# Four waits of a quantised gated feed-forward kernel: the sigmoid products' barrier, rounding of weights, high and low halves, and the third output group

**Profiler page.** How to read it: one execution, slowest core, us unless ns; L and a number is a source line. 1 busy time by engine, 2 the same in 40 slices (tenths; PEclk the granted TensorE clock), 3 DMA queues, 4 the chain that set the end, 5 groups by cost and what they waited for, 6 DMA issues and landing times.

```text
span 398.5 us, 6226 instructions
## 1 busy us (share of the span) xinstructions
PE 346.2 (87%) x1754; PEld 285.0 (72%) x1754; DVE 330.8 (83%) x700; ACT 263.0 (66%) x339; POOL 223.4 (56%) x400
## 2 busy tenths in 40 slices
PE   8979967999999999999999989999999971005997
PEld 7657744768898989989898977777677650003897
DVE  4588558975999999999999989765689899979894
ACT  3655687866576565666656544555467899999650
POOL 2656885897466473847465023222195568992462
PEclk9998999999999999999999999999999996555999
DMA  6998993955353443535332005100000000000022
GB/s 173 341 398 301 326 314 118 315 161 212 112 202 111 151 168 117 201 106 187 132 127 84 3 2 160 51 2 0 1 2 0 1 0 1 0 0 2 0 108 105
DMA packets 19850, 47.77 MB, mean 120 GB/s; under 512 B 2787, under 2 KB 8934, under 8 KB 17254
## 3 DMA queue, kind: packets, MB, share of 16 engines
q1 hardware_dynamic: 18342, 47.16, 33.8%
q10 hardware_dynamic: 1472, 0.20, 0.3%
HBM read 33.10 MB, written 12.58 MB: 115 GB/s over the span
## 4 chain that ended last, share of the span: by engine, by line
PE 59%; DVE 15%; POOL 8%; issue 6%; DMA 6%; ACT 5%; ACTq 0%; DVEq 0%; SPq 0%; POOLq 0%
PE ps L378 57%; DVE S L755 3%; DMA wscr<-wst 2%; POOL XCh L1542 2%; POOL wst L1545 2%; DMA wdr<-n_L_cond_skill_down_dram 2%; DVE O_i L752 1%; PE ps L375 1%; DMA bsr<-in_L_cond_Bs_dram 1%; DVE G L746 1%; ACT U L1307 1%; POOL C_i L1542 1%; ACT ps L1307 1%; DVE Hl L746 1%; DVE HbS L746 1%
## 5 line engine op out<-in xcount | busy, mean ns | idle before, releaser
L1626 POOL CAST xg<-XT 128x64 fp32r x264 | 81.3, 356 | 52.6 <-DVE Hl L746 25.5
L378 PE MATMUL ps<-xg,Wr 128*128 128x384 f32 (+1 forms) x480 | 98.6, 354 | 0.3 <-issue 0.3
L378 PEld LDWEIGHTS ps<-xg,Wr 128*128 128x128 f32 x480 | 85.8, 188 | 7.5 <-issue 0.6
L1307 ACT ACTIVATE Hh<-HbS 128x512 fp32r<-128x512 f32 (+2 forms) x72 | 56.5, 785 | 46.2 <-DVE HbS L746 45.9
L746 DVE TENSOR_TENSOR HbS<-Gb,ps 128x512 f32<-128x512 f32 (+2 forms) x72 | 63.2, 878 | 21.7 <-PE ps L378 18.6
L1307 ACT ACTIVATE Gb<-ps 128x512 f32<-128x512 f32 (+2 forms) x72 | 54.1, 751 | 30.5 <-PE ps L378 28.7
L746 DVE TENSOR_TENSOR Hl<-HbS,Hh 128x768 fp32r<-128x768 f32 (+2 forms) x57 | 55.2, 969 | 2.3 <-ACT Hh L1307 1.8
L752 DVE SCALAR_TENSOR_TENSOR C<-ps,Wt,C 128x32 f32 x264 | 52.4, 279 | 2.9 <-PE ps L378 2.6
L378 PE MATMUL ps<-XT,SHh 128*128 128x512 f32 x128 | 45.7, 398 | 0.8 <-DVE XT L746 0.4
L1545 POOL TENSOR_TENSOR Hl<-HbS,Hh 128x512 fp32r<-128x512 f32 x15 | 19.7, 1316 | 47.0 <-ACT Hh L1307 46.9
L1307 ACT ACTIVATE ps<-G,S 128x1024 int32<-128x1024 f32 (+1 forms) x29 | 35.6, 1250 | 6.7 <-DVE O_i L752 5.7
(11 more groups left out here) (222 smaller groups left out, 675.7 us busy)
## 6 DMA issues: line engine op xcount, KB each, us to landing
Wr<-wscr SPq DMA_DIRECT2D x20, 1024.0 KB, 4.8
wscr<-wst SPq DMA_DIRECT2D x16, 512.0 KB, 5.9
stg<-n_L_cond_skill_gate_dram SPq DMA_DIRECT2D x8, 256.0 KB, 7.6
stg<-in_L_cond_skill_up_dram SPq DMA_DIRECT2D x8, 256.0 KB, 7.9
wdr<-n_L_cond_skill_down_dram SPq DMA_DIRECT2D x8, 256.0 KB, 5.8
xscr<-X SPq DMA_DIRECT2D x8, 256.0 KB, 6.1
X<-xscr SPq DMA_DIRECT2D x8, 256.0 KB, 4.3
out_dram<-X SPq DMA_DIRECT2D x7, 256.0 KB, 2.0
```

The costliest lines, as they stand in the source:

```text
L378: return e.matmul(o_, l, r, start=start, stop=stop, skip_group_check=True)
L1307: return e.activation(o_, i_, func, **kw)
L1626: last = e.tensor_copy(xg[:, i % XR, :, T * s:T * s + T].rearrange("p a t -> p a t"), XT[:, :, :, bass.ds(regs[s - a_], 1)].rearrange("p a ...
```

**Starting point.**

| what | value |
|---|---|
| time before, median of 3 runs | 400.63 us (400.24 to 400.95) |
| span of the profiled execution | 398.5 us |
| TensorE busy | 346.2 us (87%) |
| VectorE busy | 330.8 us (83%) |
| ScalarE busy | 263.0 us (66%) |
| GpSimd busy | 223.4 us (56%) |
| chain that ended last, by engine | TensorE 59%, VectorE 15%, GpSimd 8% |

**Task.**

```python
def act_qdq(x):
    qmax = 2.0 ** (ACT_BITS - 1) - 1.0
    scale = jnp.maximum(jnp.max(jnp.abs(x)) / qmax, 1e-12)
    return jnp.clip(jnp.round(x / scale), -qmax - 1.0, qmax) * scale
...
out = out + _gemma_mlp(x, shared_gate, shared_up, shared_down)
...
x = act_qdq(x)
up = act_qdq(x @ lpbq_dequant(w_up).T)
gate = act_qdq(x @ lpbq_dequant(w_gate).T)
sig = fixed_qdq_u16(jax.nn.sigmoid(gate))
gate = act_qdq(gate * sig)
o = act_qdq(gate * up)
return o @ lpbq_dequant(w_down).T
```

**Modification.** Small steps: `I2` is made by a tensor_scalar instead of a tensor_tensor; the first of the twelve pieces is scaled and multiplied in two halves; TensorE gets five matmuls without use ahead of the transpose of that barrier. Weights: the two multiplications and the rounding of `WQ` go from VectorE (units 13 to 15) to GpSimd (after the low halves of units 12, 14 and 16). `shared_down` waits for the high half first and for the low half only ahead of its third matmul. The low half of unit 30 stands ahead of the product of unit 31 in VectorE's order, and the maximum of group 6 one unit later. The third output group is cut in halves for VectorE and GpSimd.

```diff
-        LARGEST = {10: 0, 12: 1, 14: 2, 18: 3, 22: 4, 26: 5, 30: 6, 33: 7}
+        LARGEST = {10: 0, 12: 1, 14: 2, 18: 3, 22: 4, 26: 5, 31: 6, 33: 7}
...
-        PARTS = [(0, 1, 2, 3, 4), (0, 2, 4)] + 6 * [(0, 4)]
+        PARTS = [(0, 1, 2, 3, 4), (0, 2, 4), (0, 2, 4)] + 5 * [(0, 4)]
...
-                w.wait_ge(*low_at(m))
+                w.wait_ge(a_shh, m + 1)
...
                 mm(BY[k], SD[:, 0, ws], Hh[:, m % 4, :], q == 0, False)
                 mm(BY[k], SD[:, 1, ws], Hh[:, m % 4, :], False, False)
+                w.wait_ge(*low_at(m))
                 mm(BY[k], SD[:, 0, ws], Hl[:, m % 4, :], False, q == 3).then_inc(p_sd, 1)
...
-                    w.wait_ge(d_bits, 6)
+                    w.wait_ge(k_bits, 3)
...
+            w.wait_ge(d_my, 10)
+            busy(5, bank[7], WFh[:, 0, :], WFh[:, 0:4, :].rearrange("p k c -> p (k c)"))
             turn_max(4, bank[7], col(MX2))
...
             for n in range(HK, 34):
+                if n == 31:
+                    shared_low(30)
                 if HK + 2 <= n < 32:
                     shared_hidden(n)
-                if HK + 1 < n <= 32 and not on_pool(n - 1):
+                if HK + 1 < n <= 32 and n != 31 and not on_pool(n - 1):
                     shared_low(n - 1)
...
-                if n == 13:
-                    w.wait_ge(d_bits, 3)
-                    tt(w9, w9, wide(S[:, 104:140]), MUL).then_inc(d_bits, 1)
-                if n == 14:
-                    w.wait_ge(d_bits, 4)
-                    ts(WQ[:, :, :], WQ[:, :, :], RM, RM, ADD, SUB).then_inc(d_bits, 1)
-                if n == 15:
-                    w.wait_ge(d_bits, 5)
-                    tt(w9, w9, wide(Sb), MUL).then_inc(d_bits, 1)
...
-            tt(col(I2), col(I2), col(SGQ), MUL).then_inc(d_sc, 1)
+            ts(col(I2), col(I2), col(SGQ), None, MUL).then_inc(d_sc, 1)
...
+            def product(p, h, m):
+                w.wait_ge(a_yq, p + 1 + (h != "a"))
+                return e.tensor_tensor_reduce(
+                    out=unread[:, p % 2, HALF[h]], in0=sloti(p % 3)[:, HALF[h]], in1=UA[:, p, HALF[h]], scale=1.0, scalar=0.0,
+                    op0=MUL, op1=ALU.max, accum_out=S[:, m:m + 1])
+
             for p in range(12):
-                w.wait_ge(a_yq, p + 1)
                 w.wait_ge(a_ua, nth(ACT_ORDER, f"A{p}"))
                 if p >= 2:
-                    w.wait_ge(d_o, p - 1)
...
+                    w.wait_ge(d_o, p)
+                if p == 0:
+                    product(0, "a", OM - 1).then_inc(d_o, 1)
+                product(p, "" if p else "b", OM + p).then_inc(d_o, 1)
+            w.wait_ge(d_o, 13)
+            red(col(MX3), S[:, OM - 1:OM + 12], ALU.max).then_inc(d_col, 1)
...
-                    do(sloti(p % 3), Gf[:, pc(p)], ACT.Abs, scale=col(I2)).then_inc(a_yq, 1)
+                    for h in "ab" if p == 0 else ("",):
+                        do(sloti(p % 3)[:, HALF[h]], Gf[:, pc(p)][:, HALF[h]], ACT.Abs, scale=col(I2)).then_inc(a_yq, 1)
...
             for m in range(HK, 32):
                 if on_pool(m):
                     shared_low(m)
+                if m == 12:
+                    w.wait_ge(d_bits, 3)
+                    e.tensor_tensor(w9, w9, wide(S[:, 104:140]), MUL).then_inc(k_bits, 1)
+                if m == 14:
+                    w.wait_ge(k_bits, 1)
+                    ts(WQ[:, :, :], WQ[:, :, :], RM, RM, ADD, SUB).then_inc(k_bits, 1)
+                if m == 16:
+                    w.wait_ge(k_bits, 2)
+                    e.tensor_tensor(w9, w9, wide(Sb), MUL).then_inc(k_bits, 1)
```

More of the change, by code:

```diff
@@ L225, in program @@
             sem(n) for n in ("k_xg", "p_eg", "p_eu", "a_eg", "d_eh", "a_ehh", "d_ehl", "p_ed", "d_ey"))
-        d_bits, k_zero, p_wf, a_wf, d_wf, d_mxc = (
-            sem(n) for n in ("d_bits", "k_zero", "p_wf", "a_wf", "d_wf", "d_mxc"))
+        d_bits, k_bits, k_zero, p_wf, a_wf, d_wf, d_mxc = (
+            sem(n) for n in ("d_bits", "k_bits", "k_zero", "p_wf", "a_wf", "d_wf", "d_mxc"))
         a_ci, k_ci, k_xch, k_cf, k_xcl, d_xcl = (
@@ L314, in x_half, with wide @@
             return XT[:, a, 4 * j:4 * j + 4, :].rearrange("p t b -> p (t b)")
+        Sb = S4[:, 0:36]
+        w9 = WQ[:, :, :].rearrange("p k (q i) -> p (k q) i", i=32)
+        def wide(c):
+            return c.rearrange("p (q a) -> p q a", a=1).broadcast_to([128, 36, 32])
         SX, IX, SU, IU, SG_, IG, SGQ, S2, I2, S3, I3, SXQ, SGR, TMP, MXC, MXG, MXU, MX2, MX3, RC = range(44, 64)
@@ L718, in _ @@
             for p, k in ((5, 2), (6, 2), (7, 2), (8, 3), (9, 4), (10, 4)):
-                w.wait_ge(d_o, p + 1)
+                w.wait_ge(d_o, p + 2)
                 busy(k, *wx)
@@ L1076, in scatter @@
                 last.then_inc(d_ey, 1)
[L1078 to L1082, removed]
             for s in range(2 * NM + 1):
@@ L1528, in _ @@
                     if p >= 3:
-                        w.wait_ge(d_o, p - 2)
+                        w.wait_ge(d_o, p - 1)
                     else:
                         w.wait_ge(d_y, nth(DVE_ORDER, {0: "y11a", 1: "y7", 2: "y10"}[p]))
-                    do(sloti(p % 3), Gf[:, pc(p)], ACT.Abs, scale=col(I2)).then_inc(a_yq, 1)
+                    for h in "ab" if p == 0 else ("",):
+                        do(sloti(p % 3)[:, HALF[h]], Gf[:, pc(p)][:, HALF[h]], ACT.Abs, scale=col(I2)).then_inc(a_yq, 1)
             for j in range(8):
-                w.wait_ge(*((d_oi, OPARTS[j - 2]) if j >= 2 else (d_o, 11 + j)))
+                w.wait_ge(*((d_oi, OPARTS[j - 2]) if j >= 2 else (d_o, 12 + j)))
                 do(part(j, 0, 4), G[:, :, cols(j)], ACT.Identity, scale=col(I2)).then_inc(a_sgn, 1)
@@ L1681, in _ @@
                     if p >= 8:
-                        w.wait_ge(d_o, p - 7)
+                        w.wait_ge(d_o, p - 6)
                     ts(U_if[:, pc(p)], Uf[:, pc(p)], col(IU), 0.0).then_inc(k_uq, 1)
```

**After the run.** Change in run time: -0.34%.

The changed kernel took 398.99 us in the median against 400.48 us for the kernel before, 22 runs each. The medians differ by 1.5 us. The ratio of the changed kernel to the one before is 0.9966, with a 95% interval of 0.9952 to 0.9981, which is a small gain of 1.4 us, between 0.8 and 1.9 us. The profiled executions have spans of 398.5 and 396.8 us.

A forecast was written before the change was run, and what follows sets the result against it. The prediction saw small gains in three places of the chain that ended last, with TensorE setting the shared MLP's pace: 0.5 + 0.55 + 0.4 = 1.45 us, so 399.2 us, range 397.5 to 400.5.

The forecast's parts named there:

- small waits behind GpSimd: In shared_down, two matmuls start about 0.1 us late where GpSimd makes the low half; waiting apart removes some nine, 1 us.
- stand of 0.63 us: At 247.36 us TensorE's matmuls wait for a VectorE low half behind the weight work; 0.9 us gained around there.
- The weights: Rounding work on `WQ`: GpSimd multiplications of about 2.7 us each should hold up VectorE's subtractions; 1 us given back.
- The new order of unit 30: End of shared MLP: high half comes only after the gelu of unit 31; last group ends about 0.4 us later.
- Net gain in the shared MLP: Shared MLP, where TensorE sets the pace: gains from waiting apart less weight work and later last group, 0.5 us.
- The `I2` step: At the gate times sigmoid barrier: as a tensor_scalar it should not wait for GpSimd's cast; 0.55 us gained.
- Halving the first piece: First of the twelve pieces at the barrier: gives nothing more, since ScalarE must still finish the second.
- The five idle matmuls: Ahead of the transpose of the gate times sigmoid barrier: they fit in and cost nothing.
- The third output group: At the output groups: halving it removes TensorE's wait of 0.44 us, of which 0.4 us was counted.

**Why the prediction came out right, and which of its steps did not.**

The forecast was 399.2 us, 1.45 us less than the 400.63 us it started from, and 398.99 us was measured, 1.5 us less than the 400.48 us of before in the same 22 runs. The total is right, and that is in part luck: several terms are wrong and offset each other, and the terms as the traces show them add up to 0.5 us, not to 1.45.

**The main cause of the gain is the split wait in `shared_down`**: TensorE starts two of three matmuls when the high half is there, and waits for the low half only ahead of the third. With this alone in the kernel before, the time fell from 399.44 to 398.08 us (ratio 0.9959, 0.9941 to 0.9976), and the trace from the maximum over the weights to the last addition into `C` took 45.52 us instead of 47.72. The forecast had 1.0 us for the small waits behind GpSimd and 0.9 us around the stand of 0.63 us, 1.9 us in all; 2.20 us was measured, and the parts differ. Counted from one gelu to the next, seven small waits gave 0.99 us, as forecast. Around the stand of 0.63 us only 0.27 us was gained, because a stand of 0.38 us stayed in front of the third matmul. Not in the forecast were 0.46 us at a stand of 0.67 us that ended at 238.07 us of the trace, just behind the start of the maximum over the weights, and fell to 0.21, and 0.47 us at the end of the shared MLP (3.83 to 3.36 us from the last gelu to the last addition), where the last two units are waited for one after the other.

**The weights gave back 1.03 us, the size that was forecast, by another mechanism; that the size fits is luck.** The forecast took the two multiplications on GpSimd as the cost, at 2.7 us each (in proportion, its 1.29 us for 512 elements would have given 2.9), both holding VectorE up, and gave back 1 us for them. They took 2.13 us each and did hold a VectorE subtraction (1.80 us instead of 0.69 at the first), but TensorE lost 0.30 us to the first and nothing to the second. What it stood still for, 1.35 us, was the rounding step between them (1.64 us lost from one gelu to the next), which VectorE did in 0.75 us and GpSimd did in 4.12. With that step alone back on VectorE the stretch from the maximum over the weights to their first transpose fell by 1.33 us, to 19.49; written as multiply and add on GpSimd, with the weights left unrounded, the step took 1.17 us and the stretch 19.51. On VectorE, with the split wait, the weight work cost TensorE 0.90 us; on GpSimd it cost 1.94. So the step of the prediction that failed is the pricing of GpSimd's work: only the multiplications were priced, and the rounding, the dearest of the three, was not. Moving the multiplications alone even pays 0.3 us (19.49 against 19.79 with all of the weights on VectorE, one trace each).

**The new order of unit 30 cost more than the forecast 0.4 us.** Against the kernel before the end of the shared MLP is 0.59 us longer, 4.42 instead of 3.83. But the split wait had brought it to 3.36, and putting the order back in the changed kernel gave 3.37, so the reordering costs 1.05 us in the trace. The times do not show it: with the order put back the ratio to before was 0.9965 (0.9927 to 1.0003), with the new order 0.9966. The mechanism is the one forecast: ScalarE makes the high half of unit 30 only behind the gelu of unit 31, and VectorE, which may not pass its own order, holds the product of unit 31 until then.

**Net gain in the shared MLP:** 0.5 us was forecast, and the late units got 0.11 us (47.72 to 47.61). A gain of 2.20 us was given back as 1.03 and 1.05 us.

**The `I2` step:** 0.55 us was forecast; 0.50 us was measured with nothing else changed, of which 0.09 us was lost again before the last product. Its cause is as forecast: the tensor_tensor of one column waited for a running GpSimd cast (0.74 us, ending with the cast), the tensor_scalar beside the same casts took 0.21. This is the rule of the Trainium skill, "SBUF — State Buffer", section "Who interferes with whom", in which a VectorE instruction with two SBUF inputs contends with a GpSimd instruction that reads SBUF, and the order of issue decides which of them waits. The trace agrees in this place and at `WQ`, where VectorE's subtractions began second and took 1.80 and 3.15 us instead of 0.69, ending 0.55 and 0.20 us behind GpSimd's instruction.

**Halving the first piece** was forecast to give nothing. It cost 0.16 us: the stretch of the twelve pieces took 13.99 us with the halves and 13.83 us without, both with the quick `I2` step. ScalarE begins the second piece 1.22 us behind the first scaling instead of 1.04, and the products run on behind it. The halving was not tested alone; in this stretch the two kernels compared differ by nothing else of the change.

**The five idle matmuls** were forecast to cost nothing, and taking them out changed no stretch by more than 0.07 us.

**The third output group:** 0.4 us was forecast, 0.17 us was measured from the transpose of the last barrier to the last output piece (25.58 to 25.41, and 25.41 or 25.42 in every kernel with the halves). It was not tested alone. The term was mis-sized because it was read from the one wait that the change removes: GpSimd's part of the fourth group came no earlier (11.59 us behind that transpose instead of 11.46), and a wait of 0.27 us appeared ahead of it.

**What is not explained.** The terms add up to 0.5 us in the traces (2.20 - 1.03 - 1.05 + 0.41 - 0.16 + 0.17 = 0.54), and the clock of TensorE rising earlier in the execution profiled after the change adds 0.35. The timed gain is 0.8 to 1.9 us. The rest may lie in the early stretches or in where the clock rises, both of which differ from one execution to the next; neither was settled here. How far the clock can go: of 31 runs of the kernel before on one chip, those with a mean granted clock of 0.953 took 398.9 to 399.7 us, and those with 0.940 took 401.4 to 402.4. A kernel with both the rounding and the order of unit 30 put back, which these traces point to, was not run.

**What to carry to other kernels.**

Where three matmuls use two operands that come at different times, wait for each operand in front of the first matmul that reads it; here that alone gained as much as the whole change (ratio 0.9959 against 0.9966). Before work is moved to another engine, price every instruction of it there by its own pair of operations, and ask which waiting instruction of the old engine touches the same memory. Moving an instruction forward in an in-order engine moves its wait in front of all that follows: check when its input can be there at the earliest.

**What the runs showed of the hardware.**

- GpSimd took 4.12 us for a tensor_scalar that adds and then subtracts a constant over 128 x 1152 floats, and 1.17 us for multiply and add over the same tile. VectorE took 0.75 us for the former. The Trainium skill, "GPSIMD Engine Reference", section "4.1 Engine selection", calls GpSimd roughly line-rate for elementwise work with one input; the 1.17 us fits that roughly, at 1.6 times VectorE's 0.75 for the other pair. For add and subtract on GpSimd the measurement decides: it is 3.5 times slower than its multiply and add.
- A tensor_tensor of a single element per partition took up to 0.74 us on VectorE while GpSimd ran casts of 1.1 us, and the same arithmetic as a tensor_scalar took 0.21 us.
- The granted clock rose from 1.2 to 2.4 GHz between 4.7 and 5.0 us after the start of the same pattern of seventeen idle matmuls in four kernels (one of them without the five idle matmuls before), and after 5.8, 6.1, 6.4 and 7.7 us in the others. Where it rose late, these matmuls still occupied TensorE when the column was ready, and the transpose of the barrier came up to 1 us later (2.46 against 1.48 us behind the last product).
